# An early-fusion block with fake quantization on one Trainium2 core: the tokenizer's order, its first loads, the maxima of the weights, and where reciprocal standard deviations are computed

## The chip, the cores and the metric

The kernel runs on 1 core of one Trainium2 chip. The metric is the device time of one execution in microseconds (us), the median of several runs; lower is better. The core has five engines that run side by side: TensorE (PE, matmuls and transposes), VectorE (DVE), ScalarE (ACT), GpSimd (POOL) and SyncE (SP, which issues most DMAs).

## The reference

32 images of 3 x 96 x 96 and 32 texts of 32 tokens of 256 features go in. A tokenizer cuts each image into 6 x 6 patches of 768 values, normalizes each, multiplies by a 768 x 256 matrix, and normalizes again. Together with the text tokens that is 32 x 68 tokens of 256. One attention layer of 16 heads follows with inputs, weights and output rounded to 8 bits by their greatest magnitude, then a gated FFN whose weights are rounded in blocks of 32 and whose intermediates by their greatest magnitude.

```python
def layer_norm(x, g, b):                       # tokenizer, twice
    mu = jnp.mean(x, axis=-1, keepdims=True)
    var = jnp.mean(jnp.square(x - mu), axis=-1, keepdims=True)
    return (x - mu) * jax.lax.rsqrt(var + EPS) * g + b
x = layer_norm(x, g1, b1)
x = jnp.einsum('bnp,pd->bnd', x, W_mlp) + b_mlp
x = layer_norm(x, g2, b2)
h = jnp.concatenate([x, txt], axis=1)
def fake_quant(x):
    scale = jnp.maximum(jnp.max(jnp.abs(x)) / QMAX, 1e-08)
    return jnp.clip(jnp.round(x / scale), -QMAX, QMAX) * scale
h = h + attn(_layernorm(h))    # fake_quant of input, Wqkv, Wproj, and the heads' output
h = h + ffn(_layernorm(h))
```

The reciprocal standard deviations meant here are those of the four normalizations: rsqrt(var + eps).

## The kernel before

The whole work lies in SBUF and the program is written out per engine: each engine has one block, whose statements are its queue in order, and semaphores join them. So the order of the work on an engine is the order of the code.

The tokenizer goes through nine columns g of 128 patches each (`NG`). Columns 0 to 2 are the images' lower rows, loaded first (`load_b`), 3 to 8 the upper rows (`load_a`). A column passes VectorE (`x_stats`, `x_mean`: mean and variance), an rstd, ScalarE (`norm`: x times rstd less its mean), TensorE (`tok_T`: six transposes to PSUM banks 0 to 3), ScalarE (`out_xT`: copy), TensorE (twelve matmuls with the matrix scaled by g1 and one with the bias, to bank 4 + g % 4), VectorE (`y_stats`), an rstd, ScalarE (`y_norm`), and GpSimd or VectorE (`affine`: times g2, plus b2). The bank of column g is free for column g + 4 once `y_norm` (semaphore `y_unit`) has read it. Then come the first layer norm (`x1_stats`, rstd, `x1_norm`) over 17 tiles of 128 tokens, tiles 9 to 16 the texts and 0 to 8 the image columns, and its greatest magnitude (`ln_max`, `am2`), which every token waits for. The second layer norm, over h after attention, is done in three groups of tiles, 0 to 8, 9 to 14 and 15 to 16 (`LN2`).

An rstd is made by `var` and `rstd` on VectorE and `root` on ScalarE: the variance plus epsilon, Sqrt on ScalarE, then five VectorE instructions: the reciprocal, a Newton step in three, and the product with minus the mean. The next engine waits on the semaphore `rstd`, which counts them.

```python
V.tensor_scalar(rs[:, 0, a:b], mv[:, a:b, 1], 1.0, eps, ALU.mult, ALU.add)      # var, L814
act.activation(rs[:, 1, a:b], rs[:, 0, a:b], ACT.Sqrt)                          # root, L548
```

The greatest magnitudes of Wqkv, Wproj and the biases over their partitions are made by `all_max` on GpSimd (L383). They are needed for `w_scale`, after which GpSimd rounds Wqkv (L397, L398) and Wproj (L404, L406) to integers. The affine steps of image columns 0 to 2 stand ahead of Wqkv's rounding and those of 3 to 5 behind it (L378, L379); columns 6 to 8 are VectorE's (L898, L900).

Of the kernel before, what the change touches and what calls it, by code (L numbers as in the profile page):

```python
# [20 lines left out]
P = 128  # L21
# [7 lines left out]
D = 256  # L29
# [49 lines left out]
def program(nc, x, txt, g1, b1, W_mlp, b_mlp, g2, b2, Wqkv, bqkv, Wproj, bproj, w_gate, w_up, w_down,  # L79
            scratch, out):  # L80
    ctx = ExitStack()
    with ctx:
# [107 lines left out]
        def ps16(bank):  # L190
# [5 lines left out]
                 "magic", "nmagic", "one", "spare")  # L196
# [5 lines left out]
        Y_ACT_DONE = 6  # L202
        TEXTS, IMGS = (9, 17), [(0, 3), (3, 6), (6, 9)]
# [53 lines left out]
        def _(sp):  # L257
# [21 lines left out]
            sp.dma_start(qkv_raw.rearrange("p (r f) -> p r f", r=6),  # L279
                         Wqkv.rearrange("(r p) f -> p r f", p=P)).then_inc(sem("wqkv_in"), 16)  # L280
# [9 lines left out]
            sp.dma_start(bproj_b[:, :], spread(bproj, P)).then_inc(sem("bproj_in"), 16)  # L290

# [50 lines left out]
        def _(pool):  # L342
# [12 lines left out]
            pool.wait_ge(sem("consts"), 3)  # L355
# [10 lines left out]
            pool.dma_start(mask_q[64:64 + QM, :], mask_q[0:QM, :]).then_inc(sem("mask_low"), 16)  # L366
            chain(pool.tensor_tensor(onehot[:, 0:64], ident[:, 0:64], ident[:, 64:P], ALU.add))
# [6 lines left out]
            pool.dma_start(scratch[:, N_IMG:T, :], txt).then_inc(sem("txt_stored"), 16)  # L374
# [26 lines left out]
            for g in range(3, Y_ACT_DONE):  # L401
                affine(g)
# [405 lines left out]
        def _(dve):  # L808
# [128 lines left out]
            for g in range(NB):  # L937
                x_stats(g)
                if g:
                    x_mean(g - 1)  # L940
# [689 lines left out]
```

## Time and profile before

| | us |
|---|---|
| median of 3 runs | 444.23 (443.53 to 444.81) |
| the profiled execution | 442.46 |
| its span | 440.7 |

| engine | busy us | share of the span |
|---|---|---|
| PE matmul | 312.7 | 71% |
| DVE | 304.1 | 69% |
| ACT | 234.0 | 53% |
| POOL | 97.7 | 22% |

The profile is of one execution on the one core. Its span runs from the first to the last instruction, 1.8 us less than the execution's own time. Times in the rows below are from the start of that span. A row names the line of the kernel (L378), the engine and the operation, what it writes and reads, and in brackets how long the engine had been idle before it and what ended that. A group of neighbouring instructions of one form is one row with a count (x6); its first number is then the start of the first and its second the time in which the group was busy. "PEclk" is the clock that TensorE was granted, as a share of 2.4 GHz.

### The profile page before, as it was taken

Reading aid. Unit: us, or ns where it says so; the run is one execution under the profiler, and the core shown is the slowest. Engines: PE = TensorE matmul, PEld = TensorE weight load, DVE = VectorE, ACT = ScalarE, POOL = GpSimd, SP = SyncE. Lnnn points to the kernel's source line nnn. Section 1 sums busy time; section 2 is a strip of 40 time slices with the busy share of each in tenths; the row PEclk is TensorE's granted clock in tenths of the full one; section 3 lists DMA queues with packets and bytes.
Section 4 is the critical chain, followed back from the end, with each engine's and each line's share of the span. In section 5 each row is a group of like instructions: output and inputs, shape, how many; then the busy total and the mean of one; then the engine's idle time right before and its main releaser. Section 6 shows DMA issues by size and latency. Waiting matters only on the chain.

```text
span 440.7 us, 7897 instructions
## 1 busy us (share of the span) xinstructions
PE 312.7 (71%) x3042; PEld 256.3 (58%) x3042; DVE 304.1 (69%) x573; ACT 234.0 (53%) x354; POOL 97.7 (22%) x159
## 2 busy tenths in 40 slices
PE   0898514766898999997631999998998000059997
PEld 0587414544787888886401988876887000048886
DVE  6784797597687576663997633346999999944331
ACT  1674525763367666666545233339986399033330
POOL 8113800014026698641201430000000000000000
PEclk9999685996999999999955899999999655559999
DMA  9990116064323544400000000000000000001111
GB/s 217 393 334 3 51 43 218 1 122 82 76 59 75 105 105 103 104 3 3 1 1 0 1 0 0 0 0 0 0 0 0 1 0 0 1 0 49 48 61 48
DMA packets 21476, 25.41 MB, mean 58 GB/s; under 512 B 9105, under 2 KB 18322, under 8 KB 21410
## 3 DMA queue, kind: packets, MB, share of 16 engines
q1 hardware_dynamic: 17650, 23.28, 19.8%
q10 hardware_dynamic: 3712, 0.60, 0.8%
q0 software_dynamic: 80, 1.08, 0.6%
q8 instruction: 22, 0.36, 0.3%
q14 instruction: 12, 0.10, 0.1%
HBM read 12.59 MB, written 4.46 MB: 39 GB/s over the span
## 4 chain that ended last, share of the span: by engine, by line
DVE 41%; PE 40%; ACT 8%; issue 7%; DMA 1%; POOL 1%; SPq 1%; ACTq 0%; POOLq 0%; DVEq 0%
PE ps L1603 11%; PE ps L1577 10%; PE ps L1447 4%; PE ps L1436 4%; DVE arena L1270 3%; DVE mxs L1271 3%; DVE arena L1229 3%; DVE mxs L1233 3%; DVE arena L1092 3%; DVE negm L1086 3%; DVE mxs L927 2%; PE ps L1331 2%; DVE st L905 2%; DVE arena L1069 2%; DVE mxs L1238 2%
## 5 line engine op out<-in xcount | busy, mean ns | idle before, releaser
L1577 PE MATMUL ps<-arena 128*128 (+1 forms) x384 | 89.3, 393 | 2.1 <-ACT arena L757 2.1
L1577 PEld LDWEIGHTS ps<-arena 128*128 128x128 f32 x384 | 72.5, 190 | 18.4 <-ACT arena L757 3.4
L1304 PE MATMUL ps<-ident,sc 128*128 128x128 f32 x7 | 2.8, 405 | 71.1 <-DVE sc L1273 32.9
L757 ACT ACTIVATE arena<-ps 128x544 f32 (+1 forms) x48 | 29.6, 622 | 38.9 <-PE ps L1577 38.8
L1603 PE MATMUL ps<-arena 128*128 128x256 f32 x204 | 46.9, 395 | 2.8 <-ACT arena L804 2.8
L1603 PEld LDWEIGHTS ps<-arena 128*128 128x128 f32 x204 | 40.5, 199 | 9.1 <-ACT arena L804 3.1
L1304 PEld LDWEIGHTS ps<-ident,sc 128*128 128x128 f32 x7 | 1.2, 169 | 72.6 <-issue 33.6
L675 ACT ACTIVATE arena<-arena,sc 128x544 f32<-128x544 f32 x32 | 23.9, 748 | 33.4 <-DVE arena L1092 33.4
L1086 DVE TENSOR_REDUCE negm<-ps 128x8 f32<-128x544 f32 x32 | 23.0, 718 | 26.1 <-PE ps L1425 26.1
L1436 PE MATMUL ps<-ident,arena 128*68 128x128 f32 x256 | 34.0, 277 | 5.1 <-ACT arena L682 5.1
L804 ACT ACTIVATE arena<-arena,sc 128x768 f32<-128x768 f32 x17 | 15.6, 932 | 39.8 <-DVE arena L1280 39.8
L1447 PEld LDWEIGHTS ps<-arena 128*64 128x64 f32 x1024 | 32.5, 138 | 6.6 <-issue 6.2
L1200 DVE TENSOR_REDUCE mxs<-arena x24 | 17.3, 720 | 27.2 <-ACT arena L757 27.2
L1447 PE MATMUL ps<-arena 128*64 128x17 f32 x1024 | 35.6, 211 | 0.5 <-ACT arena L690 0.5
L682 ACT ACTIVATE arena<-ps 68x512 f32<-68x512 f32 x64 | 33.8, 577 | 0.1
L1331 PE MATMUL ps<-arena 128*128 128x256 f32 x108 | 26.5, 398 | 7.1 <-ACT arena L581 6.3
L1284 DVE SCALAR_TENSOR_TENSOR h<-ps,sc,h 128x256 f32<-128x256 f32 x17 | 8.2, 484 | 31.8 <-PE ps L1603 31.8
L1436 PEld LDWEIGHTS ps<-ident,arena 128*68 128x68 f32 x256 | 25.0, 115 | 8.8 <-issue 4.4
L1331 PEld LDWEIGHTS ps<-arena 128*128 128x128 f32 x108 | 20.9, 200 | 10.6 <-issue 6.9
L1092 DVE TENSOR_TENSOR arena<-ps,negm 128x544 f32<-128x544 f32 x32 | 23.2, 725 | 1.1
L438 POOL TENSOR_TENSOR arena<-arena,rec 128x128 f32<-128x128 f32 x32 | 12.8, 402 | 48.7 <-DVE rec L1098 47.9
L1420 PE MATMUL ps<-arena,ident 64*64 64x272 bf16 x128 | 17.8, 291 | 3.0 <-DVE arena L1069 3.0
(207 smaller groups left out, 634.3 us busy)
## 6 DMA issues: line engine op xcount, KB each, us to landing
arena<-arena SPq DMA_DIRECT2D x64, 136.0 KB, 2.9
arena<-in_x SPq DMA_DIRECT2D x3, 768.0 KB, 8.3
h<-token_scratch SPq DMA_DIRECT2D x1, 2176.0 KB, 8.6
out<-h SPq DMA_DIRECT2D x17, 128.0 KB, 1.7
arena<-in_txt SPq DMA_DIRECT2D x1, 1024.0 KB, 13.9
token_scratch<-in_txt POOLq DMA_DIRECT2D x1, 1024.0 KB, 7.5
arena<-in_L_tok_W_mlp SPq DMA_DIRECT2D x3, 256.0 KB, 5.6
arena<-in_L_attn_Wqkv SPq DMA_DIRECT2D x1, 768.0 KB, 15.7
```

The costliest lines, as they stand in the source:

```text
L675: act.activation(prob[k % 3], prob[k % 3], ACT.Exp, scale=C["if2"]).then_inc(sem("probs"), 1)
L682: act.activation(pt[k % 2][0:T, 512 * u:512 * (u + 1)], ps[0:T, 4 + u, :], ACT.Copy).then_inc(sem("pt"), 1)
L757: act.activation(dst[:, 2 * m:2 * m + 2, bass.ds(GT * n, GT)], ps[:, 2 * m:2 * m + 2, 0:GT], ACT.Copy).then_inc(sem(f"{which}_out"), 1)
L1086: chain(V.tensor_reduce(negm[:, k % 2, :].rearrange("p (a r) -> p a r", a=2), s_view(k), axis=AX.X, op=ALU.max, negate=True))
L1092: V.tensor_tensor(prob[k % 3].rearrange("p (a r k) -> p a r k", a=2, k=T), s_view(k), negm[:, k % 2, :].rearrange("p (a r) -> p a r", a=2) ...
L1200: V.tensor_reduce(mxs[:, bass.ds(3 * n + m, 1)], src[:, 2 * m:2 * m + 2, bass.ds(GT * n, GT)], axis=AX.XY, op=ALU.max, apply_absolute_valu ...
L1331: mm(ps[:, 4 + g % 4, 0:D], xT[g % 2][:, k, :], w_tokg[:, k, :], start=k == 0, stop=False)
L1420: mm(ps[j:j + 64, b0 + a, 0:GT], ident16[j:j + 64, j:j + 64], mask_q[j:j + 64, :], start=True, stop=False)
L1436: ins = tr(ps[0:T, 4 + u, P * r:P * (r + 1)], prob[k % 3][:, T * d:T * (d + 1)], ident[:, :])
L1447: ins = mm(ps[64 * j:64 * j + 64, 6, VW * d:VW * (d + 1)], pt[k % 2][:, P * d + 64 * j:P * d + 64 * j + 64], vals[:, b + d, 2 * hp + j, :] ...
L1577: ins = mm(ps[:, 2 * m + a, 0:GT], w[:, c, P * (2 * m + a):P * (2 * m + a + 1)], x2T[:, c, bass.ds(GT * n, GT)], start=c == 0, stop=c == D ...
L1603: ins = mm(ps[:, t % 4, 0:D], up[:, c, P * t:P * (t + 1)], downT[:, c, :], start=c == 0, stop=c == MC - 1)
```

## The change

- Every rstd is computed on GpSimd by four instructions: variance plus epsilon, that to the power of -0.5, minus the mean, and their product. VectorE's `var` and `rstd` and ScalarE's `root` are gone, in both layer norms too. GpSimd's queue has them between its other work, in 16 places.
- The weight scaling by g1 (`wtok_g`) goes from ScalarE to GpSimd. ScalarE's first activation, a Sqrt of a constant ahead of everything, is gone.
- The three maxima over the partitions (`all_max` on GpSimd) are gone. TensorE turns the three columns ahead of the matmuls of column 7, and VectorE reduces them in one instruction.
- ScalarE's order is another: the copy of column 0 comes before the norms of columns 1 and 2. Column 6's y goes through ScalarE and GpSimd rather than VectorE (`Y_ACT_DONE`), and the image groups are columns 0 to 3, 4 to 6 and 7, 8.
- TensorE transposes column 1 in the middle of column 0's matmuls.
- SP loads Wqkv before the upper rows of the images, and issues the text's copy to scratch that GpSimd did.

```diff
-        Y_ACT_DONE = 6
-        TEXTS, IMGS = (9, 17), [(0, 3), (3, 6), (6, 9)]
+        Y_ACT_DONE = 7
+        TEXTS, IMGS = (9, 17), [(0, 4), (4, 7), (7, 9)]
...
             sp.dma_start(bmlp_row[:, :], b_mlp.rearrange("(a n) -> a n", a=1)).then_inc(sem("bmlp_in"), 16)
+            sp.dma_start(qkv_raw.rearrange("p (r f) -> p r f", r=6),
+                         Wqkv.rearrange("(r p) f -> p r f", p=P)).then_inc(sem("wqkv_in"), 16)
             load_a()
...
+            sp.dma_start(scratch[:, N_IMG:T, :], txt).then_inc(sem("txt_stored"), 16)
...
-            store_top(*IMGS[1])
-            sp.wait_ge(sem("y_dve"), 3)
-            store_top(*IMGS[2])
+            store_top(3, 6)
+            sp.wait_ge(sem("y_pool"), Y_ACT_DONE)
+            sp.wait_ge(sem("y_dve"), NG - Y_ACT_DONE)
+            store_top(6, 9)
...
+            def rstd(name, done, a, b):
+
+                r = [rs[:, k, a:b] for k in range(5)]
+                pool.wait_ge(sem(name), done)
+                chain(pool.tensor_scalar(r[0], mv[:, a:b, 1], 1.0, TOK_EPS if a < L0 else LN_EPS, ALU.mult, ALU.add))
+                chain(pool.tensor_tensor(r[3], r[0], C["half"].broadcast_to([P, b - a]), ALU.pow))
+                chain(pool.tensor_scalar(r[1], mv[:, a:b, 0], -1.0, 0.0, ALU.mult, ALU.add))
+                pool.tensor_tensor(r[4], r[1], r[3], ALU.mult).then_inc(sem("rstd"), 1)
+
+            rstd("x_mv", 1, X0, X0 + 1)
+            pool.wait_ge(sem("wtok_in"), 48)
+            pool.wait_ge(sem("g1_in"), 16)
+            for k in range(KC):
+                c = 3 * (k % 2) + k // 2
+                pool.tensor_scalar(w_tokg[:, k, :], w_tok[:, k, :], g1c[:, c:c + 1], 0.0, ALU.mult,
+                                   ALU.add).then_inc(sem("wtok_g"), 1)
+            pool.wait_ge(sem("wtok_g"), KC)
+            rstd("x_mv", 3, X0 + 1, X0 + 3)
...
-            for n in (0, 1):
-                pool.wait_ge(sem("w_max"), n + 1)
-                all_max(f"am{n}", "w_allmax", n + 1)
-            pool.wait_ge(sem("bias_max"), 1)
-            all_max("bmx", "bmx_all", 1)
+            rstd("x_mv", 4, X0 + 3, X0 + 4)
+            rstd("x_mv", 6, X0 + 4, X0 + 6)
+            rstd("y_mv", 2, Y0, Y0 + 2)
             pool.wait_ge(sem("param_in"), 32)
-            for g in range(3):
-                affine(g)
+            rstd("x_mv", NG, X0 + 6, X0 + NG)
+            affine(0)
+            affine(1)
+            rstd("y_mv", 4, Y0 + 2, Y0 + 4)
+            affine(2)
+            affine(3)
+            rstd("y_mv", 6, Y0 + 4, Y0 + 6)
+            rstd("mv_x1", 8, L0 + TEXTS[0], L0 + TEXTS[1])
             pool.wait_ge(sem("w_scale"), 1)
...
-            for g in range(3, Y_ACT_DONE):
-                affine(g)
+            rstd("mv_x1", 12, L0, L0 + 4)
+            affine(4)
+            affine(5)
+            rstd("y_mv", NG, Y0 + 6, Y0 + NG)
+            affine(6)
+            rstd("mv_x1", 15, L0 + 4, L0 + 7)
+            rstd("mv_x1", 17, L0 + 7, L0 + 9)
...
+            for a, b in LN2:
+                rstd("mv_x2", b, L0 + a, L0 + b)
...
-            act.activation(C["spare"], C["one"], ACT.Sqrt).then_inc(sem("preload"), 1)
...
+            unit(1, 0)
             out_xT(0)
-            root(2, X0 + 3, X0 + 5)
+            unit(2, 1, 2)
             out_xT(1)
...
             def weight_scales():
+                k = names.index("bmx")
+                assert names[k:k + 3] == ("bmx", "am0", "am1")
+                dve.wait_ge(sem("w_turned"), 1)
+                chain(V.tensor_reduce(sc[:, k:k + 3], ps[:, 2, 0:3 * P].rearrange("p (k n) -> p k n", k=3),
+                                      axis=AX.X, op=ALU.max))
...
-                ln_var("x2", a, b, b)
-                rstd(12 + n, L0 + a, L0 + b)
...
                 pe.wait_ge(sem("xT"), g + 1)
+                if g == 7:
+                    pe.wait_ge(sem("w_max"), 2)
+                    pe.wait_ge(sem("bias_max"), 1)
+                    for k, key in enumerate(("bmx", "am0", "am1")):
+                        ins = tr(ps[:, 2, P * k:P * (k + 1)], C[key].broadcast_to([P, P]), ident[:, :])
+                    ins.then_inc(sem("w_turned"), 1)
...
                 for k in range(KC):
+                    if g == 0 and k == KC // 2:
+                        tok_T(1)
```

The first place is GpSimd's queue between its one-off masks and the rounding of Wqkv. Before, from the text copy to the affine of column 0 (`sc` are the maxima, `arena` at L378 the y; the nameless ISA rows are the compiler's):

```order
L374 DMA token_scratch<-in_txt 32x8192 [waits pool_chain]
L383 ISA
L383 ISA sc<-sc 128x1 [waits w_max]
L383 ISA sc<-sc 128x1 [waits w_max,w_allmax]
L383 ISA sc<-sc 128x1 [waits bias_max,w_allmax]
L378 ISA
L378 TENSOR_TENSOR arena<-arena 128x256 [waits y_unit,param_in,bmx_all]
```

Now, from the affine of column 3 to the rounding of Wqkv (`rs` and `mv` are the rstds and the means and variances):

```order
L399 TENSOR_TENSOR arena<-arena 128x256 [waits y_unit,y_pool]
L400 TENSOR_TENSOR arena<-arena 128x256 [waits pool_chain]
L375 TENSOR_SCALAR rs<-mv 128x2 [waits y_mv,y_pool]
L376 TENSOR_TENSOR rs<-rs,sc 128x2 [waits pool_chain]
L377 TENSOR_SCALAR rs<-mv 128x2 [waits pool_chain]
L378 TENSOR_TENSOR rs<-rs 128x2 [waits pool_chain]
L375 TENSOR_SCALAR rs<-mv 128x8 [waits mv_x1]
L376 TENSOR_TENSOR rs<-rs,sc 128x8 [waits pool_chain]
L377 TENSOR_SCALAR rs<-mv 128x8 [waits pool_chain]
L378 TENSOR_TENSOR rs<-rs 128x8 [waits pool_chain]
L417 TENSOR_SCALAR arena<-arena,sc 128x1536 [waits xn,w_scale]
L418 TENSOR_SCALAR arena<-arena 128x1536 [waits pool_chain]
```

The three maxima and both nameless rows are gone; rstds stand between the affine steps, and the rounding of Wqkv comes behind the rstd of the eight text tiles.

The second place is the start of ScalarE's queue. Before, from its table load to the copy of column 0 (L562 scales the weights, L568 is `norm`, L577 `out_xT`):

```order
L557 ACT_TABLE_LOAD
L557 ACTIVATE sc<-sc 128x1 [waits consts]
L562 ACTIVATE arena<-arena,g1c 128x256 [waits g1_in,wtok_in]
L562 ACTIVATE arena<-arena,g1c 128x256 x5
L548 ACTIVATE rs<-rs 128x3 [waits var]
L568 ACTIVATE arena<-arena,rs 128x768 [waits rstd]
L568 ACTIVATE arena<-arena,rs 128x768 x2
```

Now:

```order
L584 ACT_TABLE_LOAD [waits rstd]
L584 ACTIVATE arena<-arena,rs 128x768 [waits consts]
L593 ACTIVATE arena<-ps 128x768 [waits xn_T]
L584 ACTIVATE arena<-arena,rs 128x768 [waits rstd]
L584 ACTIVATE arena<-arena,rs 128x768
L593 ACTIVATE arena<-ps 128x768 [waits xn_T]
```

The table load stands behind the wait for the first rstd, one norm instead of three stands ahead of the first copy, and the weight scalings are no longer there.

The third place is TensorE around column 7. Now, from the transposes of column 8 to the end of column 7 (L1287 turns the maxima in `sc`, L1294 and L1297 are the matmuls):

```order
L1266 MATMUL ps<-ident,arena 128x128 [waits xT,xn]
L1266 MATMUL ps<-ident,arena 128x128 x5
L1287 MATMUL ps<-ident,sc 128x128 [waits bias_max,w_max,xT]
L1287 MATMUL ps<-ident,sc 128x128 x2
L1294 MATMUL ps<-arena 128x256 [waits y_unit]
L1294 MATMUL ps<-arena 128x256 x5
L1297 MATMUL ps<-bias,one 128x256
```

Before, the same place:

```order
L1311 MATMUL ps<-ident,arena 128x128 [waits xT,xn]
L1311 MATMUL ps<-ident,arena 128x128 x5
L1331 MATMUL ps<-arena 128x256 [waits y_unit,xT]
L1331 MATMUL ps<-arena 128x256 x5
L1334 MATMUL ps<-bias,one 128x256
```

The matmuls of column 7 stand behind three turns, which wait for the weights' and biases' maxima in each partition.

## Rows read from the trace of the kernel before

**Rows 1.** The page's part 4: shares of the chain that ended last, by engine.

```profile
DVE 41%; PE 40%; ACT 8%; issue 7%; DMA 1%; POOL 1%; SPq 1%; ACTq 0%; POOLq 0%; DVEq 0%
```

**Rows 2.** The chain of waits, 20 to 75: start, length (us), what.

```profile
32.93 6.84 issue
39.77 0.72 POOL arena L378
...
41.37 0.73 POOL arena L378
```

**Rows 3.** Timeline of PE: start, us busy, line, operation, operands, count, idle before.

```profile
11.00 4.27 PE L1319 MATMUL ps<-arena,b1c 128*1 128x256 f32 x12 [11.00 <-DMA arena<-in_L_tok_W_mlp]
...
18.17 2.86 PE L1331 MATMUL ps<-arena 128*128 128x256 f32 x12 [0.68 <-ACT arena L577]
...
20.98 0.82 PE L1311 MATMUL ps<-ident,arena 128*128 128x128 f32 x6
...
24.34 0.82 PE L1311 MATMUL ps<-ident,arena 128*128 128x128 f32 x6
...
48.65 4.30 PE L1331 MATMUL ps<-arena 128*128 128x256 f32 x12 [6.30 <-ACT arena L581]
```

**Rows 4.** Timeline of ACT, 0 to 76.

```profile
5.21 1.28 ACT L557 ACT_TABLE_LOAD   x1 [5.21 <-issue]
...
14.56 2.87 ACT L568 ACTIVATE arena<-arena,rs 128x768 f32<-128x768 f32 x3 [1.04 <-DVE rs L824]
...
47.94 1.48 ACT L581 ACTIVATE arena<-ps,rs 128x256 f32<-128x256 f32 x3 [7.78 <-DVE rs L824]
```

**Rows 5.** Timeline of POOL, 0 to 80.

```profile
11.96 0.73 POOL L373 TENSOR_TENSOR mask<-mask,onehot 128x1 f32<-128x1 f32 x3
...
30.55 0.42 POOL L383 PARTITION_ALL_REDUCE sc<-sc  x1 [16.97 <-DVE sc L864]
...
44.60 1.54 POOL L397 TENSOR_SCALAR arena<-arena,sc 128x1536 f32<-128x1536 f32 x1
```

**Rows 6.** Timeline of DVE, 0 to 76.

```profile
9.08 1.94 DVE L843 BATCH_NORM_STATS2 st<-arena 128x6 f32<-128x384 f32 x4 [1.30 <-DMA arena<-in_x]
...
45.27 0.88 DVE L821 TENSOR_TENSOR rs<-rs 128x3 f32<-128x3 f32 x1
...
57.35 0.75 DVE L905 BATCH_NORM_STATS2 st<-arena 128x6 f32<-128x256 f32 x2
...
59.34 0.48 DVE L900 SCALAR_TENSOR_TENSOR arena<-arena,rs 128x256 f32<-128x256 f32 x1
...
70.22 0.16 DVE L1016 TENSOR_REDUCE sc<-mxs 128x1 f32<-128x4 f32 x1
```

**Rows 7.** Timeline of DVE in the second layer norm.

```profile
223.19 0.17 DVE L814 TENSOR_SCALAR rs<-mv 128x9 f32<-128x9 f32 x1
...
230.85 2.55 DVE L927 TENSOR_REDUCE mxs<-arena 128x1 f32<-128x2304 f32 x1
233.32 0.86 DVE L1165 SCALAR_TENSOR_TENSOR h<-ps,sc,h 128x256 f32<-128x256 f32 x2
...
238.77 0.16 DVE L1187 TENSOR_REDUCE sc<-mxs 128x1 f32<-128x3 f32 x1
```

**Rows 8.** Timeline of ACT in the second layer norm.

```profile
224.71 4.53 ACT L747 ACTIVATE arena<-h,rs 128x256 f32<-128x256 f32 x9 [1.10 <-DVE rs L824]
...
236.52 1.09 ACT L747 ACTIVATE arena<-h,rs 128x256 f32<-128x256 f32 x2 [1.02 <-DVE rs L824]
```

**Rows 9.** Busy us by stretch (count): PE, PEld, DVE, ACT, POOL; clock, DMA share, GB/s.

```profile
10.00:20.00 10.00, 7.81 (x32) 4.15 (x33) 7.71 (x28) 6.16 (x11) 2.57 (x11) 1.00 1.02 403
...
40.00:50.00 10.00, 3.70 (x18) 3.01 (x17) 5.18 (x14) 2.22 (x6) 8.38 (x10) 0.74 0.17 40
```

**Rows 10.** Timeline of SP's queue, 0 to 100.

```profile
5.87 1.95 SPq L260 DMA_DIRECT2D arena<-in_x  x3
```

**Rows 11.** The page's part 6: DMA issues, KB each, median us to landing.

```profile
arena<-in_x SPq DMA_DIRECT2D x3, 768.0 KB, 8.3
```

More of the change, by code:

```diff
@@ L195, in program @@
                  "sop", "bmx", "am0", "am1", "am2", "am3", "am4", "am5", "am6", "am7", "amu",
-                 "magic", "nmagic", "one", "spare")
+                 "magic", "nmagic", "one", "spare", "half")
         assert len(names) <= 64
@@ L354, in _ @@
             pool.memset(C["one"], 1.0).then_inc(sem("consts"), 1)
-            pool.wait_ge(sem("consts"), 3)
+            pool.memset(C["half"], -0.5).then_inc(sem("consts"), 1)
+            pool.wait_ge(sem("consts"), 4)
             chain(pool.memset(vals[64:P, 0:16, :, :].rearrange("p b h e -> p (b h e)"), 0.0))
@@ L544, in _ @@
             chain = Chain(act, sem("act_chain"))
-            def root(n, a, b):
-                act.wait_ge(sem("var"), n)
-                act.activation(rs[:, 1, a:b], rs[:, 0, a:b], ACT.Sqrt).then_inc(sem("root"), 1)
             for c in range(CH):
@@ L555, in _ @@
                               src.rearrange("(a p c) -> p a c", a=2, c=CH)).then_inc(sem(name), 16)
-            act.wait_ge(sem("consts"), 3)
-            act.activation(C["spare"], C["one"], ACT.Sqrt).then_inc(sem("preload"), 1)
-            act.wait_ge(sem("wtok_in"), 48)
-            act.wait_ge(sem("g1_in"), 16)
-            for k in range(KC):
-                c = 3 * (k % 2) + k // 2
-                act.activation(w_tokg[:, k, :], w_tok[:, k, :], ACT.Copy, scale=g1c[:, c:c + 1]).then_inc(
-                    sem("wtok_g"), 1)
+            act.wait_ge(sem("consts"), 4)
             def norm(g):
@@ L743, in _ @@
             for n, (a, b) in enumerate(LN2):
-                root(12 + n, L0 + a, L0 + b)
-                act.wait_ge(sem("rstd"), 12 + n)
+                act.wait_ge(sem("rstd"), 14 + n)
                 for t in range(a, b):
@@ L810, in _ @@
             V = nc.vector
-            def var(a, b, eps):
-                V.tensor_scalar(rs[:, 0, a:b], mv[:, a:b, 1], 1.0, eps, ALU.mult, ALU.add).then_inc(sem("var"), 1)
-            def rstd(n, a, b):
-                r = [rs[:, k, a:b] for k in range(5)]
-                dve.wait_ge(sem("root"), n)
-                chain(V.reciprocal(r[2], r[1]))
-                chain(V.tensor_tensor(r[1], r[2], r[2], ALU.mult))
-                chain(V.scalar_tensor_tensor(r[1], r[1], -0.5, r[0], ALU.mult, ALU.mult))
-                chain(V.scalar_tensor_tensor(r[3], r[1], 1.5, r[2], ALU.add, ALU.mult))
-                V.scalar_tensor_tensor(r[4], mv[:, a:b, 0], -1.0, r[3], ALU.mult, ALU.mult).then_inc(
-                    sem("rstd"), 1)
             def scale(mx, s, inv, qmax, least):
@@ L936, in _ @@
             dve.wait_ge(sem("x_in1"), 192)
[L937 to L940, printed above, removed]
-            x_mean(NB - 1)
-            dve.wait_ge(sem("x_mv"), NB)
-            var(X0, X0 + NB, TOK_EPS)
-            rstd(1, X0, X0 + NB)
+            x_stats(0)
+            x_mean(0)
+            x_stats(1)
+            x_mean(1)
+            x_stats(2)
+            x_mean(2)
             bias()
@@ L947, in _ @@
             x_stats(3)
+            x_mean(3)
+            y_stats(0)
             x_stats(4)
-            x_mean(3)
+            x_stats(5)
             x_mean(4)
-            dve.wait_ge(sem("x_mv"), 5)
-            var(X0 + 3, X0 + 5, TOK_EPS)
-            x_stats(5)
-            rstd(2, X0 + 3, X0 + 5)
+            x_mean(5)
+            y_stats(1)
             x_stats(6)
-            x_mean(5)
             x_stats(7)
```

123 lines of the change are left out of this document (36 added, 87 removed).

## The prediction

> **What bounds the kernel now.** I read the shares of the chain of waits first [rows 1]. Over the whole span VectorE and TensorE each carry some 40% of it, GpSimd 1%. The reader should see from this that no one engine sets the end, and that an edit pays only where it shortens a piece of the chain.
>
> Next, the chain through the tokenizer [rows 2]. After the third partition maximum GpSimd runs nothing for 6.84 us; only then does the first affine (L378) start, at 39.77. VectorE is stopped until three image columns are through it, at 1.60 each (39.77 to 41.37), its chain for rstd 6 is stretched, and ScalarE gets the scales for y 3 to 5 only at 47.9 [rows 4].
>
> TensorE [rows 3] shows the effect. A column costs it a period of 3.36 us (transposes at 20.98, the next at 24.34). Then come 6.30 us of idleness before column 7 and 4.30 us for twelve matmuls that take 2.86 at 18.17: its granted clock is 0.74 of 2.4 GHz in the stretch from 40 to 50 [rows 9], so part of it ran at 1.2 GHz. ScalarE stood still for 7.78 us before that [rows 4].
>
> After the last tokenizer matmul (about 55.7) the x1 statistics, the rstd chains and the maxima still run until the x1 maximum at 70.22 [rows 6]; TensorE has nothing to do meanwhile. The second normalization [rows 7, 8] is one chain of VectorE and ScalarE from 223.19 to 238.77.
>
> **The start.** ScalarE now begins with a table load of 1.28 us that waits for the first rstd. Before, it lay at 5.21, ahead of everything [rows 4]. The first column's statistics are ready at about 10.2: half of the four L843 instructions from 9.08, and an aggregation [rows 6]. An rstd on GpSimd is four short instructions, each waiting for the last: three such take 0.73 us at 11.96 [rows 5], 0.25 a step, so with the hop from VectorE 1.05 us plus what a power costs over a sum. I call that extra c for each value in a partition, since an rstd covers 1 to 9 image columns or tiles and its instructions have so many values. rstd 1 is there at 11.3 + c, the table at 12.6 + c, and the norm (2.87 for three at 14.56, so about 1.0) at 13.6 + c. TensorE is in the bias matmuls until 15.27 [rows 3], so the table load has 1.6 us of cover. If that cover is gone it costs its excess.
>
> Then the six transposes of column 0 end at 16.15 (0.82 the row at 20.98), its copy at 16.9 (TensorE waited 0.68 for such a copy before 18.17), and column 0 at 20.5: 2.86 us of matmuls, 0.66 net for the transposes of column 1 now in their midst, 0.1 for the bias. Before, it ended at about 21.1, where the row at 20.98 takes over. Gain 0.65 us. GpSimd's six weight scalings of 256 at about 0.5 (the 1,536-wide one takes 1.54 [rows 5]) end at 14.4 + c, under cover.
>
> The Wqkv load moves ahead of the top image. Its 768 KB are 1.95 us at the 403 GB/s of that stretch [rows 9], so the top image (three issues from 5.87 to 7.82, landing 8.3 us after an issue [rows 10, 11]) is complete near 18.3 at the latest instead of 16. Its statistics would start up to 0.7 us later than the bias row's end at 17.6 allows, and xn 3 is there at 22.2 + c where TensorE asks for it at 23.9: no cost, and if that cover of 1.7 us is gone, the excess. The text copy to scratch leaves GpSimd for SP's end; nothing needs it before 57.
>
> **The stall.** With no partition maximum, and so no 6.84 us, periods continue: column 6 ends at 20.5 + 6 x 3.36 = 40.65, column 7 at 44.3 (0.66 transposes, 0.25 for the three new turns of the maxima, 2.7), column 8 at 47.0, against 55.6. The maxima are due at 41.2; GpSimd took the first at 30.55 [rows 5], and the new order puts them some 2 us later. Each column's y_unit is there: y 3 at 37.3 for 41.3, y 4 at 42.4 for 44.3.
>
> **The tail, now GpSimd's.** From y 3 at 37.3: affines 2, 3, at 1.60 each [rows 2], end at 40.5. rstd of two 41.5 + 2c; of the eight text tiles 42.5 + 10c; Wqkv to integers (1.54 at 44.60 and a second like it [rows 5]) 45.6 + 10c; rstd of four 46.7 + 14c; affines 4, 5 49.9 + 14c; rstd of three 50.9 + 17c; ScalarE's y 6 (0.55) and affine 6 53.1; VectorE's three statistics 54.5 (0.75 for two and the aggregations [rows 6]); rstd of three 55.5 + 20c; ScalarE's five last norms at 0.5 [rows 4] 58.1; the maximum over 1,280 elements 1.45 us (2.55 for 2,304 [rows 7]). So the x1 maximum comes at 59.6 + 20c instead of 70.2: gain 10.6 - 20c, the start and the stall included. In these 20c VectorE's five Newton instructions per rstd and the Sqrt are gone too.
>
> **The second normalization.** Before, 223.19 to 224.71 are spent on one rstd, and VectorE waits in it. After, VectorE goes straight on. From 223.2: rstd of nine 1.05 + 9c, nine norms 4.53, maximum 2.47 (the 2,304-wide one), last two residuals and statistics 1.75, rstd 1.05 + 2c, two norms 1.09, maximum 0.7: 236.0 + 11c against 238.77 [rows 7, 8]. Gain 2.75 - 11c. The Sqrt table load there and Exp's second one were off the chain; I count nothing for them.
>
> **The price of a power.** No row shows one. Below, it costs what a sum costs: c = 0 (0.24 us with its step [rows 5]; less than a sum is excluded, as it is the same engine and form of instruction). The row that it is nearest to, far as it is, is the only routine beyond plain arithmetic that GpSimd runs here on one value a partition, the partition maximum: 0.42 at 30.55 [rows 5], 0.18 over the step of a sum. I take c = 0.19. The upper end I set at twice that, 0.38, since a power may be longer than a maximum.
>
> **The sum.** 13.35 - 31c. At c = 0.19 that is 7.5 us: the profiled execution's 442.46 becomes 435.0. The median of the runs lies 1.77 above that execution, so 444.23 becomes **436.7**. At c = 0: 430.9. At c = 0.38: 442.7. A measurement tells 0.3%, 1.3 us, from no change.
>
> **A rule against it.** The 256-wide operation with two inputs takes 0.72 us on GpSimd and 0.48 on VectorE [rows 2, 6]. The Trainium skill, GPSIMD Engine Reference, section 3, has GpSimd as the wrong engine for ordinary elementwise arithmetic, VectorE being about twice as fast; the wide rows agree at 1.5 times. At 1 to 9 values a step costs 0.25 us on GpSimd and the Newton chain's 0.20 on VectorE (five in the 1.0 us up to 224.7 [rows 7, 8]), and four replace six plus a Sqrt: that is the 7.5 us. By the rule, with twice 0.20 for a step, each rstd would cost 0.6 more, with seven of them on the path: the sum would be 3.3 us.
>
> **Rivals.**
> *Slow power, slower kernel.* If GpSimd works a power out partition after partition and not in all at once, the same path carries 31 values at a high c. From c = 0.43 the kernel is slower. At c = 0.7, 31c is 21.7: 8.4 slower, 452.6, and the text rstd of eight then costs 5.6 us more, with the integers, affines and scores behind it in GpSimd's queue. For: no row excludes it. Against: the partition maximum's 0.42 for one value in all 128 partitions.
> *Code load.* The 6.84 us stall stands before the first plain instruction behind another routine's. If the first power had the same, rstd 1 would be at 18.3, past its 1.6 us of cover: 5.2 us of the gain goes, to 441.9. For: the two nameless ISA rows around the maxima (L383, L378) in the order before, the second just ahead of the stall. Against: the new order has no such row before the power. The Trainium skill, GPSIMD Engine Reference, section 2.1, has about 6 us at the first call of freshly loaded code, with no instruction to see; the 6.84 us of [rows 2] agree.
> *Shared access.* VectorE's two-input L821 took 0.88 us at 45.27, under GpSimd's 1,536-wide instruction [rows 5, 6]; its sisters take 0.16 or 0.17. More small work on GpSimd could meet VectorE's statistics; if each of 13 rstds loses 0.3 us, 3.9 of the gain goes: 440.6. Against: the statistics read one input.
> *Nothing changes.* Stall and tail shift but another wait ends last, such as the stores of the image columns. The last of them was issued only after affine 8 on VectorE (0.48 a half at 59.34 [rows 6], two tiles later at 64), and would now go at about 57; the scores need them long after 70. Then 444.
>
> **How the numbers follow.** Forecast 0.64 (c from 0 to 0.38), slow power 0.14, code load 0.08, shared access 0.10, nothing 0.04. The range runs from c = 0 (430.9, to 430.5 for the roundings) to c = 0.38 (442.7), which takes in code load and shared access; outside lie the slow power and nothing, 0.18. Faster by over 0.3%: 0.64 + 0.08 + 0.10, less 0.02 for a high c together with one of the other losses, 0.80. Within 0.3%: nothing and those 0.02, 0.06. Slower: 0.14.
>
> **What would show it.** No gap on GpSimd after 32; columns 7 and 8 on TensorE without idleness, ending near 47; start-to-start distances of power to next instruction 0.25 + c n for n values, from which c can be read; the x1 maximum at 59.6 + 20c, thus 63.4; from the first group's last aggregation (223.2 before) to the x2 maximum 12.8 + 11c instead of 15.6. Wrong if TensorE idles before column 1, 2 or 4 (late rstd), if VectorE is still waiting for the turned maxima when GpSimd is free for the integers, or if a gap of some 6 us opens before L376.

## The result and the profile after

The changed kernel takes 436.88 us (median of 4 runs, 436.41 to 438.67), the kernel before beside it 443.98 (443.53 to 444.81): a ratio of 0.9845, 95% interval 0.9814 to 0.9877, so 1.2 to 1.9% faster. The forecast was 436.7 in a range of 430.5 to 442.7.

The execution that was profiled is the slowest of the four, 438.67 us with a span of 436.6; the kernel before had been profiled in an execution of 442.46, faster than any of its four here. The two profiled executions therefore differ by 3.8 us where the medians differ by 7.1. Both kernels were profiled once more for that reason (the last two experiments).

TensorE in the tokenizer, timeline of the kernel after:

```profile
10.87 5.28 PE L1274 MATMUL ps<-arena,b1c 128*1 128x256 f32 x12 [10.87 <-DMA arena<-in_L_tok_W_mlp]
16.07 1.18 PE L1266 MATMUL ps<-ident,arena 128*128 128x128 f32 x6
18.25 1.53 PE L1294 MATMUL ps<-arena 128*128 128x256 f32 x6 [0.99 <-ACT arena L593]
19.62 0.82 PE L1266 MATMUL ps<-ident,arena 128*128 128x128 f32 x6
20.27 1.46 PE L1294 MATMUL ps<-arena 128*128 128x256 f32 x6
21.57 0.28 PE L1297 MATMUL ps<-bias,one 65*128 65x256 bf16 x1
```

Against [rows 3], the bias matmuls take 5.28 us instead of 4.27. Column 0 ends at 21.85, 0.7 later than before and not 0.65 earlier. From there the columns follow without idleness: column 8 ends at 48.4, where the kernel before had 55.8. The stall is gone.

GpSimd from the rstd behind the affine of column 3 on:

```profile
41.49 0.19 POOL L375 TENSOR_SCALAR rs<-mv 128x2 f32<-128x2 f32 x1
41.77 0.70 POOL L376 TENSOR_TENSOR rs<-rs,sc 128x2 f32<-128x2 f32 x1
42.55 0.19 POOL L377 TENSOR_SCALAR rs<-mv 128x2 f32<-128x2 f32 x1
42.83 0.20 POOL L378 TENSOR_TENSOR rs<-rs 128x2 f32<-128x2 f32 x1
43.11 0.20 POOL L375 TENSOR_SCALAR rs<-mv 128x8 f32<-128x8 f32 x1
43.40 1.64 POOL L376 TENSOR_TENSOR rs<-rs,sc 128x8 f32<-128x8 f32 x1
45.12 0.20 POOL L377 TENSOR_SCALAR rs<-mv 128x8 f32<-128x8 f32 x1
45.41 0.20 POOL L378 TENSOR_TENSOR rs<-rs 128x8 f32<-128x8 f32 x1
45.60 1.55 POOL L417 TENSOR_SCALAR arena<-arena,sc 128x1536 f32<-128x1536 f32 x1
...
56.21 0.95 POOL L399 TENSOR_TENSOR arena<-arena 128x256 f32<-128x256 f32 x1 [0.68 <-ACT arena L597]
57.24 0.83 POOL L400 TENSOR_TENSOR arena<-arena 128x256 f32<-128x256 f32 x1
59.63 0.20 POOL L375 TENSOR_SCALAR rs<-mv 128x3 f32<-128x3 f32 x1 [1.56 <-DVE mv L901]
```

This shows the price of a power. From the start of L376 to that of L377 are 0.78 us at two values (41.77 to 42.55) and 1.72 at eight (43.40 to 45.12); one value takes 0.67, nine 1.90. So a power takes about 0.52 + 0.152 n us for n values. A plain step here takes 0.28 (42.55 to 42.83), so the power costs about 0.24 + 0.152 n over it; the expectations below set 0.25 for a plain step, and so 0.27 + 0.152 n. GpSimd's queue is all but full from 38.25 to 58: it now sets the tail. Its last affine takes 0.95 and 0.83 instead of 0.73 each, beside VectorE's two-input L891 (56.09 to 56.57 and 57.01 to 57.49).

VectorE at the end of the tail, beside [rows 6]:

```profile
55.57 0.48 DVE L889 SCALAR_TENSOR_TENSOR arena<-ps,mv,arena 128x256 f32<-128x256 f32 x1 [5.10 <-POOL rs L378]
...
64.11 1.49 DVE L914 TENSOR_REDUCE mxs<-arena 128x1 f32<-128x1280 f32 x1 [1.82 <-ACT arena L603]
65.63 0.16 DVE L974 TENSOR_REDUCE sc<-mxs 128x1 f32<-128x4 f32 x1
```

The x1 maximum is at 65.63, against 70.22 before and 63.4 in the forecast. VectorE stood idle for 5.10 us ahead of L889, waiting for GpSimd.

Later, two rows answer for what the clock took back in this execution:

```profile
201.17 4.42 PE L1467 MATMUL ps<-ident,ffn_w 128*128 128x128 f32 x24 [0.42 <-issue]
```

```profile
200.00:206.00 6.00, 5.28 (x51) 4.97 (x48) 1.63 (x6) 3.32 (x7) 0.62 (x2) 0.72 0.01 1
```

The first is TensorE's timeline, the second the windows view, whose sixth figure from the left behind the stretch's length is the granted clock. These 24 transposes of FFN weights, which stand on the chain that ends last, took 2.95 us in the trace of before. Here the granted clock over 200 to 206 is 0.72: for a part of them TensorE had 1.2 GHz. Just ahead of them it had been busy for 46.70 of 50 us (150 to 200) at 1.00. In the second trace of this kernel (below) it had been busy for 46.26 of the same 50 and kept 1.00 from 200 to 206. What decides between the two stays open.

### The profile page after: what moved, and what is told of

The parts are those of the page before. It is cut to its first block, busy times and chain, and to the rows that moved or that the text cites. A ratio compares the mean times of both kernels' runs of the same rounds, so it can differ in the third digit from the quotient of the medians.

```text
span 436.6 us, 7866 instructions
## 1 busy us (share of the span) xinstructions
PE 313.3 (72%) x3045; PEld 256.4 (59%) x3045; DVE 287.7 (66%) x488; ACT 227.6 (52%) x332; POOL 124.7 (29%) x228
## 4 chain that ended last, share of the span: by engine, by line
PE 43%; DVE 35%; ACT 8%; issue 6%; POOL 6%; DMA 1%; SPq 1%; ACTq 0%; POOLq 0%; DVEq 0%
PE ps L1566 11%; PE ps L1540 11%; PE ps L1410 4%; PE ps L1399 4%; DVE arena L1225 3%; DVE mxs L1226 3%; DVE arena L1184 3%; DVE mxs L1188 3%; PE ps L1294 3%; DVE arena L1049 3%; DVE negm L1043 3%; POOL rs L376 2%; DVE arena L1026 2%; DVE mxs L1193 2%; ACT arena L689 1%
## 5 line engine op out<-in xcount | busy, mean ns | idle before, releaser
L1566 PE MATMUL ps<-arena 128*128 128x256 f32 x204 | 46.8, 394 | 2.8 <-ACT arena L810 2.8
L1566 PEld LDWEIGHTS ps<-arena 128*128 128x128 f32 x204 | 40.4, 199 | 9.1 <-ACT arena L810 3.1
L1294 PE MATMUL ps<-arena 128*128 128x256 f32 x108 | 25.0, 380 | 1.0 <-ACT arena L593 1.0
L1294 PEld LDWEIGHTS ps<-arena 128*128 128x128 f32 x108 | 19.7, 190 | 3.6 <-issue 1.2
```

The source lines that it names most:

```text
L1294: mm(ps[:, 4 + g % 4, 0:D], xT[g % 2][:, k, :], w_tokg[:, k, :], start=k == 0, stop=False)
L1566: ins = mm(ps[:, t % 4, 0:D], up[:, c, P * t:P * (t + 1)], downT[:, c, :], start=c == 0, stop=c == MC - 1)
```

## The experiments

Their times are medians, beside 443.54 to 445.03 for the kernel before on the same chips. Where spans are compared, it is between traces in which these transposes took equally long. Other work of TensorE still varies from trace to trace: the 34 transposes behind the x1 maximum take 5.4 to 6.9 us, and the 34 behind the x2 maximum 5.3 to 6.6.

**The power replaced by a multiplication.** Part changed: every rstd becomes the variance plus epsilon times -0.5, in place of its power of -0.5. The results are wrong in value; all else stays.

```diff
-chain(pool.tensor_tensor(r[3], r[0], C["half"].broadcast_to([P, b - a]), ALU.pow))
+chain(pool.tensor_tensor(r[3], r[0], C["half"].broadcast_to([P, b - a]), ALU.mult))
```

> The changed kernel with the power instruction (L376) made a multiplication by -0.5; every rstd is wrong in value, all else stays. Theory: GpSimd's chain is the path through the tail and the second normalization, with 7 rstds and 31 values on it; a power costs 0.27 us plus 0.152 per value over a plain step (its start-to-start distances 0.67, 0.80, 0.95, 1.10, 1.41, 1.72 and 1.90 us for 1, 2, 3, 4, 6, 8 and 9 values, against 0.25), so 7 x 0.27 + 31 x 0.152 = 6.6 us go: 430.3. Rival: the power is mostly beside other work, under 2 us: 435 or more.

430.89 us (429.45 to 431.30), ratio 0.9697 [0.9674, 0.972]. VectorE's two maxima:

```profile
61.48 0.16 DVE L974 TENSOR_REDUCE sc<-mxs 128x1 f32<-128x4 f32 x1
...
228.88 0.16 DVE L1142 TENSOR_REDUCE sc<-mxs 128x1 f32<-128x3 f32 x1
```

The x1 maximum is 4.15 earlier than in the kernel after; the x2 maximum (235.11 there) another 2.08 earlier. Its span is 429.4, 7.2 below that of the kernel after, with bias matmuls of 5.28 us in both and weight transposes of 4.45 and 4.42. By the price above, the seven powers on the path (2, 8, 4, 3 and 3 values; 9 and 2) should give 4.24 and 2.15, the former less a wait of 0.42 us for the weight scale that now stands ahead of L417: 3.82. Of the 4.15, 0.3 come from before them, as column 0 ends at 21.53 instead of 21.85. So the powers are on the path, and the price holds. The last 1.0 of the 7.2 lies behind the x2 maximum, 0.6 of it in the 34 transposes there (5.53 instead of 6.13), so it is not the powers'; the other 0.4 is not traced.

**Every power twice.**

```diff
+chain(pool.tensor_tensor(r[2], r[0], C["half"].broadcast_to([P, b - a]), ALU.pow))
 chain(pool.tensor_tensor(r[3], r[0], C["half"].broadcast_to([P, b - a]), ALU.pow))
```

> The changed kernel with each power computed twice, one after the other. Theory: 7 more powers on the path with 31 values, each with its step 0.52 + 0.152 per value: 3.6 + 4.7 = 8.3 us more, 445.2; the start does not suffer, its norm is ready at 14.0 + 0.7 where the bias matmuls end at 16.1. Rival: the cover is thin elsewhere too and TensorE begins to wait between columns: 447 or more.

447.25 us (443.29 to 448.18), ratio 1.0074 [1.0049, 1.01]. The profiled execution spans 441.9; that is 7.8 over the second trace of the kernel after (434.1, below), with the 24 transposes at 2.95 us in both. The 7.8 is near the expected 8.3 by an offset. The x2 maximum is 9.64 later (241.68 for 232.04). In the tail, 0.5 of that are the start (column 0 ends at 21.31 for 20.82, 0.3 of it because column 1's transposes start later behind column 0's first six matmuls), 5.5 the five powers, and about 0.7 the power of the last two tiles, which in the kernel after hides beside ScalarE's norms. The second normalization is 2.96 longer. Then 1.8 are made up behind the x2 maximum, 1.2 of them in the 34 transposes (5.33 for 6.54). The rest of the median's 10.4 lies in executions whose mean granted clock was lower (0.870 or below at 447 us and more, 0.876 at 443.29 and 443.96). The median falls in the rival's range. In the profiled execution TensorE does not wait between columns 1 and 8; the slower ones have no trace, so for them the rival stays open.

**The maxima alone: the kernel before, its three partition maxima turned on TensorE, at column 5.** VectorE reduces them as in the kernel after, and TensorE waits for the scales ahead of column 6.

```diff
-                all_max(f"am{n}", "w_allmax", n + 1)
...
-            all_max("bmx", "bmx_all", 1)
...
+                if g == 5:
...
+                    for k, key in enumerate(("bmx", "am0", "am1")):
+                        ins = tr(ps[:, 2, P * k:P * (k + 1)], C[key].broadcast_to([P, P]), ident[:, :])
```

> The kernel before with one part of the change: the three partition maxima are turned by TensorE (ahead of column 5's matmuls) and reduced by VectorE, none on GpSimd; everything else as before, Sqrt and Newton steps too. Theory A: the 6.84 us stall is all that held this stage, and the rstds on GpSimd with their order cost more than they give: affines from 32.9, no idleness of TensorE, the x1 maximum near 61, 9 us gained: 435. Theory B: the stall is half of it and the new order and the rstds off VectorE bring the rest: 440.

437.81 us (436.62 to 439.50), ratio 0.9874 [0.9841, 0.9907]: between the numbers of the two theories, 2.8 above the one and 2.2 below the other. The trace decides: with the 24 transposes at 2.95 us its span is 435.1, 5.6 below that of the kernel before, so taking the maxima off GpSimd gives by itself nearly everything. The x1 maximum is at 65.34, with every Newton chain still there, 4.9 earlier than before and not the 9 of theory A. TensorE still waits 1.17 us before column 7, for scales that stand behind these steps in VectorE's queue:

```profile
37.28 1.34 DVE L811 TENSOR_TENSOR rs<-rs 128x8 f32<-128x8 f32 x1
38.66 0.17 DVE L812 SCALAR_TENSOR_TENSOR rs<-rs 128x8 f32<-128x8 f32 x1
38.86 1.32 DVE L813 SCALAR_TENSOR_TENSOR rs<-rs 128x8 f32<-128x8 f32 x1
...
65.34 0.16 DVE L1010 TENSOR_REDUCE sc<-mxs 128x1 f32<-128x4 f32 x1
```

Two instructions with two inputs take 1.34 and 1.32 us instead of 0.17, each until one of GpSimd's 1,536-wide conversions (37.06 and 38.70) is through. VectorE is busy without a pause from them to the y scales at 42.90, so that the 2.3 us reach TensorE is read from the order and not tested.

**The maxima back on GpSimd in the kernel after.**

```diff
             rstd("y_mv", 4, Y0 + 2, Y0 + 4)
...
+                all_max(f"am{n}", "w_allmax", n + 1)
...
+            all_max("bmx", "bmx_all", 1)
             affine(2)
```

TensorE's three turns and VectorE's reduction of them are gone.

> The changed kernel with the three partition maxima given back to GpSimd, behind its rstd of y 2 and 3. Theory: a gap of 6.9 us follows them, of which 1 us falls into GpSimd's idleness before column 2's affine (35.9 to 38.25): 5.9 us more, 442.8. Rival: the queues absorb it, since VectorE and TensorE have work: under 2 us, 438.5.

448.02 us (447.15 to 448.57), ratio 1.0097 [1.0081, 1.0114], slower than the kernel before, and 5 more than expected. GpSimd's timeline:

```profile
35.16 0.20 POOL L378 TENSOR_TENSOR rs<-rs 128x2 f32<-128x2 f32 x1
41.01 1.31 POOL L404 PARTITION_ALL_REDUCE sc<-sc  x3 [5.65 <-issue]
49.11 0.71 POOL L399 TENSOR_TENSOR arena<-arena 128x256 f32<-128x256 f32 x1 [6.79 <-issue]
```

There are two gaps, not one: 5.65 us ahead of the maxima and 6.79 behind them. VectorE had the maxima of each partition ready at 34.4, so the first gap is no wait for them. Gaps and maxima together take 13.75 us, of which 2.3 fall into idleness that was there ahead of column 2's affine; the span is 11.2 over the second trace of the kernel after. In the kernel before, a first gap would lie in the 17 us in which GpSimd had nothing to do [rows 5]; it cannot be seen there. The Trainium skill, GPSIMD Engine Reference, section 2.1, has about 6 us for the first call of freshly loaded code; the trace agrees, once in each direction.

**The second normalization by root and Newton step.**

```diff
-                rstd("mv_x2", b, L0 + a, L0 + b)
...
+                ln_var("x2", a, b, b)
+                rstd(1 + n, L0 + a, L0 + b)
```

> The changed kernel, with the three rstds of the second normalization by root and Newton step again (ScalarE and VectorE), the tokenizer's all still by the power. If the power is what gained there (the stage from the last aggregation of the first group to the x2 maximum took 15.58 before and 15.08 after), that stage is 15.6 here and the time +0.5 us against the changed kernel, about 437.4, with a load of the Sqrt table that lies off the chain. The rival, that the power gained nothing there: stage 15.1, time 436.9 as the changed kernel.

436.91 us (435.44 to 438.47), ratio 0.985 [0.9826, 0.9873]. The medians can't tell it from the kernel after; the number is the rival's 436.9. The stage can: 218.22 to the x2 maximum at 233.81 is 15.59 us, against 15.08 there. The theory holds by the trace, and no time shows it.

**Wqkv loaded late again**, the `dma_start` of `qkv_raw` moved behind the top image and the other loads:

> The changed kernel, with the load of Wqkv back behind the top image and the other loads. If the early load costs nothing, as predicted, only x statistics 3 move (they waited 0.47 for the image in the changed kernel, and wait no more) and the time is 436.9, within 0.5. The rival, that the later landing of the top image shifts the columns: column 0 still ends at 21.7, columns from 3 on come earlier and the time is 0.5 to 1 lower. If instead Wqkv comes late for its maximum, the turned maxima, and VectorE behind them, come later and the time is higher.

436.94 us (435.64 to 438.44), ratio 0.9853 [0.983, 0.9877]; span 434.2, where the kernel after's second trace has 434.1. The early load costs nothing that these runs can show.

**Exp's table loaded early.**

```diff
+            act.activation(C["spare"], C["one"], ACT.Exp).then_inc(sem("preload"), 1)
```

> The changed kernel, with one more activation (Exp on a spare value) ahead of the first norm, so that the table load lies at 5 to 6 us again and not behind the first rstd. By my theory the table load is under cover of the bias matmuls (norm 0 done at 14.05, bias matmuls end at 16.1): norm 0 comes about 1.3 earlier, TensorE the same, time 436.9 within 0.5. The rival: if the table is loaded again before the norms' own function, nothing moves at all; if the load was a cost, column 0 ends before 21.7 and the time falls by up to 1.3.

437.65 us (437.23 to 438.17), ratio 0.9866 [0.9845, 0.9887]. The load is at 5.34 again and the first norm at 11.37 instead of 13.02; the copy of column 0 starts at 17.11 (17.30 after), as TensorE comes out of bias matmuls of 5.27. The load is under cover, as predicted. The median lies 0.25 us outside the half microsecond that was expected, on the slower side, so an early load at least gains nothing.

**The new order with every rstd by root and Newton step.**

```diff
-            rstd("y_mv", 6, Y0 + 4, Y0 + 6)
...
+            root(8, Y0 + 4, Y0 + 6)
...
+            rstd(8, Y0 + 4, Y0 + 6)
```

> The changed kernel in its new order, with the turned maxima and the loads, but every rstd (13 in the tokenizer and 3 in the second normalization) by root on ScalarE and Newton step on VectorE, none on GpSimd. In the tail GpSimd then carries only affines and the integers: without its seven rstds the 31 values' 6.6 us and the plain steps (7 x 0.8) leave its queue, while VectorE and ScalarE take up 6 instructions and a root each (about 1.4 us a piece, some of it in their own waits). Theory A, that the rstds on GpSimd cost about what they save, since the maxima alone gave nearly the whole gain: 435 to 438, the x1 maximum within 1.5 us of 65.6. Theory B, that the power on GpSimd is a real part of the gain: 440 or more. Theory C, that GpSimd's power was the bottleneck of the tail: x1 maximum at 62 or before and a time under 434.

446.76 us (444.51 to 448.42), ratio 1.0059 [1.0041, 1.0077]. Theory A is wrong and B right: in this order, and as I placed the steps, the power on GpSimd is worth some 10 us. TensorE's timeline shows where:

```profile
42.89 2.83 PE L1345 MATMUL ps<-arena 128*128 128x256 f32 x12 [0.22 <-ACT arena L578]
...
52.01 2.83 PE L1345 MATMUL ps<-arena 128*128 128x256 f32 x12 [2.49 <-ACT arena L578]
```

The order has 13 small tokenizer rstds in place of 11, each going from VectorE to ScalarE and back, and each standing in front of statistics in VectorE's queue. TensorE waits five times from 26 us on; column 8 ends at 54.9, and the x1 maximum is at 74.18, 8.55 later than in the kernel after. Another placing may be better, as the third experiment in the old order is; that was not tried.

**Wqkv's integers on VectorE.**

```diff
-            chain(pool.tensor_scalar(qkv_raw, qkv_raw, C["iqkv"], MAGIC, ALU.mult, ALU.add))
...
+            chain(V.tensor_scalar(qkv_raw, qkv_raw, C["iqkv"], MAGIC, ALU.mult, ALU.add))
             y_stats(8)
...
```

> The changed kernel, with Wqkv made into integers by VectorE (the multiplication ahead of y_stats 8, where VectorE waited 1.50 us, the conversion behind it) and not by GpSimd (3.20 us of its queue, 45.60 to 48.80). If GpSimd's queue sets the tail, as the run without powers showed, its rstd of four ends 3.1 earlier, every later step of it too, and the x1 maximum comes at 62.5 instead of 65.6: 433.8 us. VectorE's affines 7 and 8 then start at 52.4 and its maximum of the text must be through by 51.7. The rival, that another wait (the columns of TensorE, VectorE's own queue) ends last as soon as GpSimd is faster: 436 to 437.

436.26 us (435.07 to 437.36), ratio 0.982 [0.9768, 0.9873]: not the 433.8 of the theory but in the rival's range, on a chip on which the kernel before took 445.03, 1.0 more than beside the kernel after. The x1 maximum is at 63.80, 1.83 earlier than after and not 3.1; 0.3 of that is the start, as column 8 ends at 48.12 for 48.41. The span, 435.3, is 1.3 below that of the kernel after, with transposes of 4.48 and 4.42. The rival's other wait is not what the trace shows: VectorE still stands idle, for 2.62 us, until GpSimd has its rstd. GpSimd pays for what VectorE does:

```profile
45.97 1.63 POOL L376 TENSOR_TENSOR rs<-rs,sc 128x4 f32<-128x4 f32 x1
...
48.93 1.38 POOL L400 TENSOR_TENSOR arena<-arena 128x256 f32<-128x256 f32 x1
```

The power of four values took 1.01 us and this affine 0.72 in the kernel after; VectorE's 1,536-wide instructions run from 46.58 to 47.57 and from 48.80 to 49.73. They read one input each. So 1.3 us of the 3.1 are lost, and another 0.36 in a wait of GpSimd for VectorE's statistics ahead of the power. The Trainium skill, GPSIMD Engine Reference, section 1, has contention with VectorE instructions that have two SBUF inputs or run in a 2-port mode. The third experiment's trace agrees with the first kind. For the second, this trace has 1,536 values in 0.99 us where VectorE's maximum took 1.45 for 1,280, which fits a faster mode; the mode itself no row shows.

**And the text rstd in two halves.** This is the last kernel with one more change, and with the weight scales later in VectorE's queue.

```diff
...
+            rstd("mv_x1", 4, L0 + TEXTS[0], L0 + TEXTS[0] + 4)
             affine(2)
             affine(3)
             rstd("y_mv", 6, Y0 + 4, Y0 + 6)
-            rstd("mv_x1", 8, L0 + TEXTS[0], L0 + TEXTS[1])
+            rstd("mv_x1", 8, L0 + TEXTS[0] + 4, L0 + TEXTS[1])
```

> As the last, and the rstd of the eight text tiles in two of four: the first ahead of affine 2, where GpSimd stood idle 2.33 us (costs it 1.82 and nothing on the path), the second where the eight stood (1.82 instead of 2.49); the weight scales behind the statistics of x1 tiles 0 to 3 in VectorE's queue. By the same theory another 0.7 us: x1 maximum at 61.8, time 433.1. By the rival nothing over the last kernel; if the first of the two delays affine 2, up to 0.1 of it is lost.

435.38 us (434.59 to 436.18), ratio 0.9806 [0.9752, 0.986]. The expected 433.1 is missed by 2.3. The x1 maximum is at 62.24, in an execution whose bias matmuls took 4.30 us. Column 8 ends 0.9 earlier than in the last experiment, so of the 1.56 between the two x1 maxima about 0.65 are the change's, near the expected 0.7. It is the fastest kernel with right results here; its interval and that of the kernel after overlap, so the traces argue for it more than the times do.

**Both kernels profiled again.**

> The changed kernel unchanged, profiled in another execution. Its first profile was of an execution of 438.67 us at a granted clock of 0.879 with the 24 FFN weight transposes at 201.17 in 4.42 us; its other executions had 0.882 and about 436.7. If the difference is that clock alone, this one shows at 0.882 the transposes in 2.95 us, the x1 maximum again at 65.6 (within 0.4) and the x2 maximum 1.5 us earlier than 235.11, about 233.6, at some 436.7 us. The rival: the maximum at 65.6 varies from execution to execution, and the 1.8 us come from the tokenizer.

> The kernel before unchanged, profiled in another execution. Its profile was of 442.46 us at a clock of 0.880; most of its executions have 0.873 and about 444. If that is the same clock fall, an execution at 0.873 shows the FFN weight transposes (2.95 us at 205.79 then), or a like piece of TensorE's work, about 1.5 us longer, with the x1 maximum at 70.2 as it was. The rival: the tokenizer itself takes longer in these executions, and the x1 maximum comes at about 71.7.

The kernel after: 436.06 us at a clock of 0.882, span 434.1. The kernel before: 444.83 us at 0.873, span 443.0. Rows of the kernel after, TensorE and then VectorE:

```profile
10.92 4.51 PE L1274 MATMUL ps<-arena,b1c 128*1 128x256 f32 x12 [10.92 <-DMA arena<-in_L_tok_W_mlp]
...
20.55 0.27 PE L1297 MATMUL ps<-bias,one 65*128 65x256 bf16 x1
...
199.58 2.95 PE L1467 MATMUL ps<-ident,ffn_w 128*128 128x128 f32 x24 [0.42 <-issue]
```

```profile
64.60 0.16 DVE L974 TENSOR_REDUCE sc<-mxs 128x1 f32<-128x4 f32 x1
...
232.04 0.15 DVE L1142 TENSOR_REDUCE sc<-mxs 128x1 f32<-128x3 f32 x1
```

Rows of the kernel before, TensorE, VectorE, and TensorE again at column 7:

```profile
10.91 5.28 PE L1319 MATMUL ps<-arena,b1c 128*1 128x256 f32 x12 [10.91 <-DMA arena<-in_L_tok_W_mlp]
...
207.06 4.48 PE L1504 MATMUL ps<-ident,ffn_w 128*128 128x128 f32 x24 [0.42 <-issue]
```

```profile
71.22 0.16 DVE L1016 TENSOR_REDUCE sc<-mxs 128x1 f32<-128x4 f32 x1
```

```profile
48.87 5.32 PE L1331 MATMUL ps<-arena 128*128 128x256 f32 x12 [6.16 <-ACT arena L581]
```

The clock theory is right for 1.5 us in either kernel: the transposes take 2.95 or 4.42 to 4.48, and while they run the granted clock is 1.00 in the second trace of the kernel after (199.58 to 202.53) and 0.62 in its first (201.17 to 205.59). It is not all. In both kernels the x1 maximum comes 1.0 later in the trace with the long transposes, so the rivals hold for that part, but its cause is TensorE again. In the kernel after it is the bias matmuls and the six transposes behind them, 5.28 and 1.18 against 4.51 and 0.88, which end column 0 at 21.85 and not 20.82. The granted clock reads 1.00 from 10 to 17 in the first trace, so it does not tell why; that stays open. In the kernel before, column 0 ends at 21.06 in spite of 5.28; there it is the last row, the twelve matmuls of column 7 behind the stall, 5.32 against 4.30 [rows 3], at a granted clock of 0.53 (48.87 to 54.20) against 0.65 (48.60 to 53.00). At 2.4 GHz such twelve take 2.8.

So like is to be compared with like. Traces with transposes of 2.95 us: 440.7 to 434.1, 6.6 us. With long ones: 443.0 to 436.6, 6.4 us. In both pairs 5.6 of it are there at the x1 maximum (70.22 to 64.60, 71.22 to 65.63) and 0.5 in the second normalization; 0.4 are in the 34 transposes behind the x1 maximum (6.85 to 6.47, 5.81 to 5.39), which the change does not touch. The medians add some 0.6: of the kernel before, most executions had the lower clock (0.872 or 0.873, 443.4 to 445.2 us), of the kernel after most the higher (0.882, 436.1 to 437.0).

## Why the prediction was right, and where it missed

The median came out 0.2 from the forecast, and that closeness is luck in part. The sum said 7.5 us, and traces alike in the transposes say 6.4 to 6.6, 0.4 of it in transposes that the forecast had at nothing. The two kernels' usual clocks, which the forecast did not have either, made up for most of the rest.

- **The start** missed. Instead of a gain of 0.65 us it is 0.3 where the bias matmuls take 4.51 and a loss of 0.7 where they take 5.28: I took their 4.27 for fixed. And TensorE waits 0.99 us for the first copy in both traces, not 0.68. The cover of the table load held (seventh experiment), and so did the costless early load of Wqkv (sixth).
- **The stall** went as forecast. The columns run in periods of 3.36, and column 8 ends at 48.4, or about 1.0 earlier in the second trace (47.0 forecast).
- **The tail** ends at 65.63 and 64.60 in the two traces for the 63.4 of the forecast. In the second, affine 3 ends at 40.4 where the forecast had 40.5, as affine 2 starts with y 2 and not with y 3: the start does not reach the tail. Of the 1.2 us behind it about 0.6 are in the five rstds (the powers 4.24 instead of 3.8, and plain steps of 0.28 instead of 0.25), 0.3 in affine 6 (0.95 and 0.83 for twice 0.73, beside VectorE's two-input instructions), and the rest in hops between engines and the last norms. Shared access was a rival, priced at 3.9 us; it is real and far smaller here. It was held against it that the statistics read one input; the ninth experiment shows that one-input instructions can slow GpSimd too.
- **The price of a power** was mis-sized in form. I had 0.19 a value; measured are 0.24 an instruction and 0.152 a value. The seven on the path make 6.4 us and not the 5.9 of my sum, since most carry two to four values, where the fixed part weighs most. The slow power, with a break-even of c = 0.43, is refuted: 0.152 a value.
- **The second normalization** gained 0.5 (15.58 to 15.08), for 0.66 forecast. The forecast's own terms add up to 12.64 + 11c and not to the 12.8 + 11c that it gives, so they say 0.84.
- **Code load** ahead of the first power did not come: it starts at 10.50, 0.09 us behind the end of the instruction before it. The rival had its mechanism right, as far as the gaps of the fourth experiment show it, and its place wrong: they stand at the change to and from the partition maximum.
- **The rule against GpSimd** would have made the sum 3.3 us. A plain step costs 0.28 there against 0.20 on VectorE, less than twice, and the powers cost 6.4 us over plain steps. Still the rstds belong there in this order, as the eighth experiment shows. That it is because VectorE and ScalarE don't stop for them, and not because they are faster, is how I read TensorE's waits there; no run separates the two.

What the prediction did not see is how the parts hang together. It put its 7.5 us down to small steps that are cheaper on GpSimd, but the removal of the partition maxima alone gives 5.6 of the 6.6 us (third experiment, 440.7 to 435.1). The new order and the powers together give the last 1.0; the order without the powers, as placed in the eighth experiment, loses it all and more. My working added the parts up as though each paid by itself.

## What to carry to other kernels

Look first for a gap on GpSimd beside an instruction of another kind, and count it on both sides: taking the routine away was worth nearly the whole change. Where a chain of tiny instructions hops between engines, its cost can be the place that it takes in their queues; an engine with little to do may win although each step is slower there. Before two traces are subtracted, compare a piece of work that the change doesn't touch: here 24 transposes differed by 1.5 us, a fifth of the effect.

## What was unexpected in the hardware

- GpSimd stands still twice around its partition maxima, with nothing to wait for that the profile shows: 5.65 us ahead of them and 6.79 behind them.
- A power costs 0.52 + 0.152 n us for n values in each partition.
- GpSimd and VectorE slow each other both ways: VectorE's 0.17 us became 1.34 under GpSimd's wide conversion, GpSimd's 1.01 became 1.63 under VectorE's, though the latter reads one input.
- The same 24 transposes take 2.95 or 4.42 us from one execution of the kernel after to the next, with a mean granted clock of 0.882 or 0.879 over the whole span. The twelve bias matmuls at the start vary too, 4.51 or 5.28, and there the granted clock does not show it.
